# Window attention: tokens on the partitions up to the sum, transposes by DMA, and the projection among the next image's rows

## The edit

The attention's output and the convolution's now both have tokens on the partitions (`O[P, N1, N2, CP]`), so they are summed there: VectorE reads P times V with the attention weight, and eight of sixteen banks of the convolution are scaled and added by VectorE, the other eight are scaled by ScalarE into `tmp` and added by GpSimd. P is normalised in one fp32 tile `Pn`, split into fp16 halves `ph` by ScalarE and GpSimd, and each half is turned by its own transposing DMA. The sum's fp16 halves `xc` are turned likewise. The scores take quarters of the array (a head's 64 channels on one half of the rows) in place of the block diagonal, and P times V takes quarters too. The projection of an image's rows stands among the next image's rows, the last image's behind everything. Loads from the third image on, and all stores, go by one row of windows and one half of the channels.

```diff
         @block.sync
...
-            def spread_k(i, r):
-
-                sp.wait_ge(qk_lo, i * R4 + 4 * r + KC)
-                for e in range(2):
-                    p = slice(DH * e, DH * (e + 1))
-                    sp.dma_start(kd_rows[p, :, :, e], k[p]).then_inc(k_spread, 16)
-
-            def spread_p(i, r):
...
-                sp.wait_ge(pt_lo, i * R2 + 2 * (r + 1))
-                for e in range(2):
-                    p = slice(DH * e, DH * (e + 1))
-                    sp.dma_start(PT_rows[p, :, e], pt[p]).then_inc(p_spread, 16)
...
+            def turn_p(g):
+                sp.wait_ge(p_hi, g + 1)
+                if g >= 2:
+
+                    sp.wait_ge(pv_done, g - 1)
+                for u in range(2):
+                    if u:
+                        sp.wait_ge(p_lo, g + 1)
+                    sp.dma_start_transpose(PT[:, g % 2, u],
+                                           ph[:, u].rearrange("p g e k -> p (g e k)")).then_inc(p_turned[g % 2], 16)
+
+            def turn_xc(i, r):
...
+                sp.wait_ge(xc_hi, n + 1)
...
+                for u in range(2):
+                    sp.dma_start_transpose(xc_t(r)[:, u], xc(u, r)).then_inc(xc_turned[r % 2], 16)
+
+            def store(i, r):
+                sp.wait_ge(res_done, 2 * (i * N1 + r + 1))
+                for kc in range(KC):
+                    sp.dma_start(rows_of(out_v[i][:, kc], r, r + 1),
+                                 rows_of(xb[:, i % 2, kc], r, r + 1)).then_inc(stored[r], 16)
...
             for i in range(B):
...
+                for r in range(N1):
+                    g = i * N1 + r
+                    if i and r == 0:
+                        turn_xc(i - 1, 0)
+                        turn_xc(i - 1, 1)
+                    if i and r:
+                        store(i - 1, r - 1)
+                    if i and r >= 2 and i + 1 < B:
+                        load(i + 1, r - 2)
+                    if i >= 2 and r < 2:
+                        load(i, N1 - 2 + r)
+                    if i and 0 < r < N1 - 1:
+                        turn_xc(i - 1, r + 1)
+                    if r:
+                        turn_p(g - 1)
+                if i:
+                    store(i - 1, N1 - 1)
+                turn_p(i * N1 + N1 - 1)
...
+            last = B - 1
+            turn_xc(last, 0)
+            turn_xc(last, 1)
+            for r in range(N1):
+                if r + 2 < N1:
+                    turn_xc(last, r + 2)
+                store(last, r)
...
         @block.tensor
...
-            def scores(i, r, g):
...
-                for n, (u, v) in enumerate(PASSES):
-                    m = nc.tensor.matmul(tokens(ps[DH * w:DH * (w + 1), SB + b, s:s + T2]), q[:, u, ob, t:t + DH],
-                                         kd[:, v, ob, :, 2 * p + w], start=(n == 0), stop=(n == NP - 1))
...
-            def transpose_p(i, r):
...
+            def scores(g):
...
+                for p in range(PAIRS):
+                    for ob in range(KC):
+                        for n, (u, v) in enumerate(PASSES):
+                            for e in range(2):
+                                for w in range(2):
+                                    t, at = (2 * p + w) * T, (p * KC + ob) * T
+                                    m = nc.tensor.matmul(ps[DH * w:DH * (w + 1), SB + e, at:at + T],
+                                                         q[DH * e:DH * (e + 1), u, ob, t:t + DH],
+                                                         k[DH * e:DH * (e + 1), v, ob, t:t + T],
+                                                         start=(n == 0), stop=(n == NP - 1))
+                m.then_inc(s_done, 1)
...
+                                    m = nc.tensor.matmul(
+                                        ps[DH * e:DH * (e + 1), OB + b, jj * CP + ob * DH:jj * CP + (ob + 1) * DH],
+                                        PT[DH * e:DH * (e + 1), g % 2, u, j // 2 * KC + ob, DH * (j % 2):DH * (j % 2 + 1)],
+                                        vq[DH * e:DH * (e + 1), v, x, ob * DH:(ob + 1) * DH, y],
+                                        start=(n == 0), stop=(n == NP - 1))
...
-            def transpose_conv(i, r):
...
+            def project_out(i, r, bank):
+
+                g, last = i * N1 + r, i + 1 == B
+                pe.wait_ge(xc_turned[r % 2], 32 * (g // 2 + 1))
...
             for i in range(B):
                 ahead = i + 1 < B
...
+                if i:
+                    conv_is_read(i - 1)
+                    scores(i * N1)
+                    project_v(i, 0, 0)
+                    project_v(i, 0, 1)
+                    project_qk(i, 1, (0, 1))
+                    project_out(i - 1, 0, OB)
+                for r in range(1, N1):
+                    if r > 1:
+                        project_qk(i, r, (0, 1))
+                    project_v(i, r, 0)
+                    if taps_first(i, r) is not None:
+                        build_taps(taps_first(i, r), r)
+                    project_qk(i, r, (2, 3))
+                    project_v(i, r, 1)
+                    if r == N1 - 1:
+                        scores(i * N1 + r)
+                    if r >= 2:
+                        attend(i, r - 2)
+                    if taps_second(i, r) is not None:
+                        build_taps(taps_second(i, r), r)
+                    if i:
+                        project_out(i - 1, r, OB if r < 2 else QKB)
+                    if r < N1 - 1:
+                        scores(i * N1 + r)
+                if ahead:
+                    project_qk(i + 1, 0, (0, 1))
+                attend(i, N1 - 2)
+                convolve(i, range(FIRST))
+                if ahead:
+                    project_qk(i + 1, 0, (2, 3))
+                convolve(i, range(FIRST, SECOND))
+                attend(i, N1 - 1)
+                convolve(i, range(SECOND, BANKS))
+            conv_is_read(B - 1)
+            for r in range(N1):
+                project_out(B - 1, r, (OB, QKB)[r % 2])
```

More of the change, by code:

```diff
@@ L76, in window_attention_block @@
         QK_ORDER = (2, 3, 0, 1)
-        CONVB = (SB, VB, QKB, SB, VB, OB, SB, QKB)
-        CTB = (OB, QKB)
-        LAST_V = max(n for n, bank in enumerate(CONVB) if bank == VB)
+        CONVB = (VB, VB + 1, SB, SB + 1, QKB, QKB + 1, VB, SB, OB, OB + 1, QKB, VB + 1, SB + 1, QKB + 1, VB, SB)
+        BEFORE = [max((m for m in range(n) if CONVB[m] == CONVB[n]), default=None) for n in range(BANKS)]
+        FIRST, SECOND = 4, 8
+        BY_ACT = (0, 2, 4, 6, 8, 10, 12, 14)
+        BY_DVE = tuple(n for n in range(BANKS) if n not in BY_ACT)
+        NA, ND = len(BY_ACT), len(BY_DVE)
         xb = sb("xb", [P, 2, KC, HW])
@@ L166, in window_attention_block @@
         x_second = sem("x_second_rows_loaded")
-        x_loaded = sem("x_loaded")
-        stored = sem("stored")
+        x_third = sem("x_last_rows_loaded")
+        x_image = sem("x_second_image_loaded")
+        x_row = [sem(f"x_row{r}_loaded") for r in range(N1)]
+        stored = [sem(f"row{r}_stored") for r in range(N1)]
         xf_ready = sem("xf_ready")
@@ L185, in window_attention_block @@
         p_ready = sem("p_ready")
[L186 to L189, removed]
+        p_hi = sem("p_hi")
+        p_lo = sem("p_lo")
+        p_turned = [sem(f"p_transposed{n}") for n in range(2)]
         pv_done = sem("pv_done")
@@ L281, in tap_part, with tap_bank @@
+        def tap_bank(g):
+            return QKB if g and g % 2 == 0 else OB
         def tap_part(g, u, e):
             n = min(WB, T - g * WB)
[L284 to L293, removed]
@@ L296, in window_attention_block, with taps_first, taps_second @@
[L296 to L301, removed]
+            return (tap_cols[DH * e:DH * e + T, u, :, DH * e + g * WB:DH * e + g * WB + n],
+                    ps[DH * e:DH * e + T, tap_bank(g) + u, 0:n * P].rearrange("p (k c) -> p c k", k=n))
+        def taps_first(i, r):
+            return 2 * r - 1 if i == 0 and 0 < r < N1 - 1 else None
+        def taps_second(i, r):
+            return 2 * r if i == 0 and 0 < r < N1 - 1 else None
@@ L303, in window_attention_block, with xc_by_dve, xc_dve_count, xc_pool_count @@
+        def xc_by_dve(i, r):
+            return r == 0 or (i + 1 == B and r % 2 == 0)
+        def xc_dve_count(i, r):
+            return sum(xc_by_dve(a, b) for a in range(i + 1) for b in range(N1) if (a, b) <= (i, r))
+        def xc_pool_count(i, r):
+            return i * N1 + r + 1 - xc_dve_count(i, r)
         block = ctx.enter_context(nc.Block())
@@ L306, in _ @@
         def _(sp):
[L307 to L313, removed]
             sp.dma_start(bnp[:], bn).then_inc(bn_loaded, 16)
@@ L363, in _ @@
[L363 to L366, removed]
-                    sp.dma_start(rows_of(out_v[last][:, kc], lo, hi),
-                                 rows_of(xb[:, last % 2, kc], lo, hi)).then_inc(stored, 16)
-            sp.wait_ge(stored, (last * PIECES + KC * (len(cuts) - 1)) * 16)
+            for kc in range(KC):
```

(229 more changed lines are left out.)

669 lines of the change are left out of this document (233 added, 436 removed).

## The program it belongs to

```python
x = (x - bn_mean) * bn_gamma / sqrt(bn_var + EPS) + bn_beta
xw = windows(x)                                   # (windows, 256, 7, 7)
q, k = einsum('oc,bchw->bohw', w_qk, xw)          # 4 heads x 64 channels x 49 tokens each
v = einsum('oc,bchw->bohw', w_v, xw)
attn = softmax(q^T k / sqrt(64))                  # 49 x 49 for each head
x_spa = attn @ v
xc = x_spa * attn_w + conv3(v) * c3_w + conv5(v) * c5_w + conv7(v) * c7_w + v
out = shortcut + einsum('oc,bchw->bohw', w_proj, images(xc))
```

## The kernel as it stood

| what | value |
|---|---|
| time, median of 3 runs | 581.42 us (580.87 to 585.67) |
| profiled execution, slowest core | span 579.8 us |
| TensorE busy (matmul) | 513.6 us, 89% |
| VectorE busy | 404.5 us, 70% |
| ScalarE busy | 337.8 us, 58% |
| GpSimd busy | 209.2 us, 36% |
| DMA packets | 44041, 53.88 MB |

### One profiled run, no edit

The page is one execution under the profiler, slowest core; times in us unless marked ns, Lnnn a source line. Parts: engine busy times, 40 slices in busy tenths (PEclk is TensorE's granted clock), DMA queues, the critical chain, the costliest instruction groups (busy, mean ns, idle before and its releaser), DMA issues.

```text
span 579.8 us, 21190 instructions; the slowest of 8 cores (576.7 to 579.9 us)
## 1 busy us (share of the span) xinstructions
PE 513.6 (89%) x9557; PEld 394.3 (68%) x9557; DVE 404.5 (70%) x731; ACT 337.8 (58%) x593; POOL 209.2 (36%) x195
## 2 busy tenths in 40 slices
PE   0888888887998989998998999999998999998895
PEld 0566666665975767676975677677875767776862
DVE  8777666664589657765489666766489766764595
ACT  1768888885543666765443666765352666753431
POOL 9333333333055333543055333453054333431031
PEclk9989999999999999999999999999999999999998
DMA  7352465222000777433000577434000572223007
GB/s 182 64 141 58 95 165 134 58 58 58 5 1 1 208 209 192 121 94 78 3 1 1 177 219 199 136 70 100 4 3 0 172 209 71 58 65 80 2 1 222
DMA packets 44041, 53.88 MB, mean 93 GB/s; under 512 B 5680, under 2 KB 37424, under 8 KB 43952
## 3 DMA queue, kind: packets, MB, share of 16 engines
q1 hardware_dynamic: 43952, 52.53, 34.0%
HBM read 13.99 MB, written 12.85 MB: 46 GB/s over the span
## 4 chain that ended last, share of the span: by engine, by line
PE 48%; DVE 27%; ACT 9%; DMA 6%; POOL 4%; issue 3%; SPq 3%; POOLq 0%; DVEq 0%; ACTq 0%
PE ps L481 14%; PE ps L499 11%; DMA PT<-pt 6%; PE ps L579 6%; DVE xb L962 6%; PE ps L620 5%; PE ps L540 4%; POOL Pn L413 4%; PE ps L517 3%; DVE Pn L914 3%; DVE mx L912 3%; ACT xf L713 3%; DVE O L947 3%; PE ps L555 3%; PE ps L598 2%
## 5 line engine op out<-in xcount | busy, mean ns | idle before, releaser
L481 PE MATMUL ps<-xn,wqk 128*128 128x392 f16 x768 | 143.5, 335 | 0.6 <-DVE k L871 0.3
L413 POOL TENSOR_TENSOR Pn<-Pn,rs 128x392 f32<-128x392 f32 x64 | 55.3, 866 | 228.0 <-DVE rs L923 228.0
L481 PEld LDWEIGHTS ps<-xn,wqk 128*128 128x128 f16 x768 | 70.2, 97 | 54.4 <-issue 3.5
L499 PE MATMUL ps<-wv,xn 128*64 128x128 f16 x3072 | 98.0, 220 | 2.2 <-issue 2.2
L499 PEld LDWEIGHTS ps<-wv,xn 128*64 128x64 f16 x3072 | 88.0, 110 | 14.8 <-issue 13.7
L421 POOL TENSOR_TENSOR xc<-O,xc 128x392 f16<-128x392 f32 x47 | 43.2, 933 | 118.2 <-ACT xc L767 118.2
L620 PE MATMUL ps<-xc,wp 128*128 128x392 f16 x384 | 70.2, 333 | 5.8 <-DVE xb L962 5.5
L713 ACT ACTIVATE xf<-xb,bna 128x392 f32<-128x392 f32 x64 | 69.4, 1093 | 9.0 <-DVE bna L867 8.8
L733 ACT ACTIVATE vc<-ps 128x512 f16<-128x512 f32 x64 | 38.3, 599 | 52.1 <-PE ps L499 43.7
L555 PE MATMUL ps<-PT,vc 128*64 128x98 f16 x1536 | 53.1, 224 | 9.5 <-DMA PT<-pt 6.9
L555 PEld LDWEIGHTS ps<-PT,vc 128*64 128x64 f16 x1536 | 49.7, 154 | 13.4 <-DMA PT<-pt 8.1
(11 more groups left out here) (73 smaller groups left out, 712.9 us busy)
## 6 DMA issues: line engine op xcount, KB each, us to landing
kd<-k SPq DMA_DIRECT2D x64, 196.0 KB, 3.4
PT<-pt SPq DMA_DIRECT2D x64, 196.0 KB, 3.7
xb<-in_x SPq DMA_DIRECT2D x24, 392.0 KB, 6.6
out_x<-xb SPq DMA_DIRECT2D x24, 392.0 KB, 4.9
out_x<-xb SPq DMA_DIRECT2D x2, 980.0 KB, 5.9
xb<-in_x SPq DMA_DIRECT2D x2, 784.0 KB, 8.3
xb<-in_x SPq DMA_DIRECT2D x2, 588.0 KB, 7.3
out_x<-xb SPq DMA_DIRECT2D x2, 588.0 KB, 4.5
```

The lines of the kernel that those rows point to most:

```text
L413: nc.gpsimd.tensor_tensor(Pw[:, b], Pw[:, b], rs[:, b].unsqueeze(2).broadcast_to([P, N2, T]), ALU.mult).then_inc(p_ready, 1)
L481: m = nc.tensor.matmul(tokens(ps[:, QKB + g % 2, 0:ROW]), wqk[:, u, kc, h * P:(h + 1) * P], xn[:, v, r % 2, kc, :, 0:T], start=(n == 0 and ...
L499: m = nc.tensor.matmul(ps[DH * e:DH * (e + 1), VB + b, j % WB * CP:(j % WB + 1) * CP], xn[:, u, r % 2, kc, j], wv[:, v, kc, e], start=(n = ...
```

## Expected

TensorE was taken to bound the kernel (513.6 of 579.8 us), VectorE its end. TensorE's 15 to 33 us less, against perhaps 5 us of loss at the end, with DMAs hidden, led to 567 us, range 530 to 640.

## On the chip

Change in run time: +9.3%.

The changed kernel takes 636.94 us, median of 4 runs, beside 581.81 us for the kernel before: 1.0927 times as long, 95% interval 1.0876 to 1.0978. One of the four runs, of 654.25 us, had two cores at a granted clock of 0.90 where the others had 0.94 to 0.96, and the ratio leaves it out. The profiled execution spans 635.0 us on its slowest core, 55.2 us more than before. TensorE's busy time rose from 513.6 to 544.1 us although two kinds of its work are gone, and its idle time rose from 66.2 to 90.9 us: 30.5 + 24.7 = 55.2. (For the kernel before these are core 5's numbers; its groups of instructions are core 7's, which is 0.1 us longer and 1.9 us busier.)

What follows compares the result with a forecast made beforehand.

Steps and rivals of the forecast that it cites:

- Sum on TensorE: minus 73, plus 40 to 58, so 15 to 33 us less.: TensorE mid-image: removing both fp32 transposes saves 73 us, quartered scores and P times V add 40 to 58.
- two estimates for the cut matmuls: Scores and P times V, each 1536 to 3072 matmuls: at 22 to 25 ns, 135 to 154 us replace 95.5.
- a cost of each instruction: Scores and P times V: part of today's 27 and 35 ns per matmul, so halving columns will not halve time.
- no gain and perhaps 5 us of loss: The end, bound by VectorE: less sum and residual work, but each row needs xc halves, two transposing DMAs and projection.
- all that fits behind TensorE: Rows of about 15 us: SyncE's four 256 KB transposing DMAs, at up to 3 us apiece, hide behind TensorE.
- The stalls: TensorE's waits in the rows (for P and PT) shrink; new ones at each image's start take their place.
- strongest way to the other side: Transposing DMAs take 4 us or more, rows wait 18 to 20, last image follows; about 650 us (slower overall: 0.36).

## Review

### Why the prediction was wrong

The forecast was 567 us, within 530 to 640. The measured 636.94 us lies 3 us inside the upper edge of that range, and on the other side of the kernel before.

**The main cause.** The change took 73 us of transposes from TensorE, and its new layouts made two other matmul streams about half as fast. P times V now reads V as its moving operand, 4 fp16 numbers apart: 98.2 us in place of 53.6. Reading the same tile at unit stride, with the same counts, brought it to 56.4 us and the kernel from 637 to 604; that read takes numbers that are not the window's, so it shows the price and is no repair. The convolution writes its results 8 words apart in PSUM, so that eight channels of a window lie together: 90.9 us in place of 49.8. That stride alone, put into the kernel before, raised the line to 88.7 us and the kernel from 582 to 617. A slower end adds to this: 59 us after the last convolution in place of 33. With the two strides removed and the end put in a better order the kernel took 585 us, 1.0029 times the kernel before (0.9994 to 1.0065): these three edits take back the whole net loss.

The page "SBUF — State Buffer" of the Trainium skill, section "Door 1: The DMA port swizzle", says in a note that "any non-contiguous PSUM access pattern significantly slows down matmuls". By that rule the convolution's writes had to become slower, and the trace agrees: 59 ns a matmul against 32. The kernel before also wrote permuted, in pairs of neighbouring words, at 32 ns, and with all 64 results side by side the changed kernel took 34, so here it is the step from pairs to single words that shows. The same note of the Trainium skill lets an access to bf16, which is as wide as fp16, stride by 8 numbers at no cost; the runs differ, 32 ns at a stride of 4 and 18 at unit stride, and the measurement decides.

**The step that failed: "Sum on TensorE: minus 73, plus 40 to 58, so 15 to 33 us less."** TensorE became 30.5 us busier. The sum held the removed and the cut matmuls and took the convolution's as unchanged, since their number and shape stay; their output pattern does not, and that was +41 us. It also held no term for the clock: the output projection, the same 384 matmuls, took 13 us more, 9 of them in the last image's end, where the granted clock had a mean of 0.73 in place of 0.98. Its two estimates for the cut matmuls, at 22 to 25 ns apiece, were both off, in opposite ways. It reasoned that part of the old 27 ns of a scores matmul is a cost of each instruction, so that halving the columns would not halve the time. The scores, spread over four quarters, took 10.9 ns, less than half, so no cost of 22 ns per instruction stands in the way. P times V took 32 ns, for its read, and 18 with a read at unit stride. Together they took 131.6 us, just under the forecast 135 to 154, by chance. The page "TensorEngine Tiling (Array Packing)" of the Trainium skill, section "Instruction Overhead", gives an overhead of about 60 cycles for each matmul; the scores' 10.9 ns, 26 cycles at 2.4 GHz, from one matmul to the next are below that, and for matmuls spread over four quarters the measurement decides.

**The end: "no gain and perhaps 5 us of loss".** The place was right, the size was not: 26 us of loss. The prediction counted work, and the loss is a loop. VectorE's program put the low half of a row behind the residual of an earlier one, and SyncE issued two transposing DMAs and two stores for each row one after another. Two rows took 13 to 15 us. With all low halves made ahead of the residuals the kernel took 623.71 us, 13 less, and the rows then followed SyncE's issues without a gap, 4.3 to 4.7 us a row.

**The DMA path: "all that fits behind TensorE".** This held in the rows. A transposing DMA landed after 4.0 to 4.6 us, and from 160 to 545 us TensorE waited 6.2 us for them in all. The stalls shrank as forecast: TensorE's idle time before the transposes of P and before P times V, 12.5 and 9.4 us, came down to 4.1 us before P times V. New ones stand before the convolution (9.1 us), and 5.0 of the 6.2 us are for the turned sum. The forecast's strongest way to the other side, transposing DMAs of 4 us or more apiece, rows waiting 18 to 20 us for the queue and a time of 650 us, had the 4 us to a landing right and a time close to the measured one, but not the cause, as the rows did not wait; only at the end do the transposes' issues and landings lie on the path.

**Why the removed work would not have paid even so.** With the three edits together TensorE was 37 us less busy than in the kernel before and 44 us more idle. In the last image's end alone it waited 21.6 us for the turned sum, where the end of the kernel before has 8.4 us of idle time in all. Another part is shown elsewhere: when only the convolution's writes were repaired its line fell by 38 us and the kernel by 9.5, as TensorE then waited for the results that ScalarE hands to GpSimd's sums (7.9 us), for the last row's turned P (11.2 us) and longer for the turned sum (40.9 in place of 33.9 us), and the clock was lower beside these waits, 0.83 in place of 1.00 from 270 to 301 us. Giving GpSimd 4 of 16 banks in place of 8 brought 15 us more. How far the rest could be had with another order was not tried, nor a layout of V that gives P times V its unit stride and the right numbers.

### What to carry to other kernels

A change of layout is costed for every instruction that touches the tile, also those whose number and shape stay: write down the innermost stride of each operand of TensorE, the moving read and the PSUM write, before and after. In a stage with a serial end, follow one row through all queues, since an engine's program order can close a loop that no engine's busy time shows. When the bounding engine is relieved, look at what ends next in that stage before booking the saving.

### What the hardware showed that was not expected

- A matmul of 64 columns whose results lie 8 fp32 words apart in PSUM takes 57 to 61 ns (the kernel after, the kernel before with that stride, and two more runs), against 32 to 36 with pairs or all 64 side by side.
- A quarter-array matmul that reads 64 fp16 numbers at a stride of 4 takes 32 ns against 18 at unit stride; the scores, spread over all four quarters with 49 columns, take 10.9 ns.
- With the convolution's results side by side, a reader takes every 64th word in place of neighbours. VectorE's sum, which reads them in PSUM, took 688 ns before that and 687 ns with it; GpSimd's sum, which reads them in SBUF, 1285 and 1549.
- VectorE's subtraction for a low half (128 x 1024) took 1.2 us, and 2.8 us in the median of four while GpSimd made four of its own; GpSimd's four then took 11.4 us in place of 8.5.
- From 450 to 545 us the DMA queue's packets, nearly all under 512 bytes, took 88.4% of the 16 engines' time, and TensorE was still busy for 92.4 of those 95 us.
